# Set-up in another order: two modulation columns first, the second pair of x and the first mask cells loaded sooner, later weights prepared inside bodies 0 and 1

**Trace summary.** One profiled execution on the slowest core, in us unless ns is written; L12 is line 12 of the kernel. 1 busy time (PEld: TensorE's weight loads), 2 busy tenths in 40 slices (PEclk: granted clock), 3 DMA queues, 4 the chain that ended last, 5 costly groups with the idle time before them and its releaser, 6 DMA issues.

```text
span 641.7 us, 17325 instructions
## 1 busy us (share of the span) xinstructions
PE 622.9 (97%) x5580; PEld 539.4 (84%) x5580; DVE 506.9 (79%) x1116; ACT 479.6 (75%) x1722; POOL 290.7 (45%) x354
## 2 busy tenths in 40 slices
PE   7899999999999999999999999889998999999997
PEld 7778888888898888888888888779987888888886
DVE  4887887878788878778787887878866888888886
ACT  5887877877978878778779797758876656565653
POOL 4353444443443534444534434536654355445552
PEclk9999999999999999999999999999999999999999
DMA  7212011010110110110101102023342121222111
GB/s 237 66 31 52 12 48 42 19 44 17 44 44 8 44 49 12 44 39 21 44 13 48 44 1 63 15 62 98 111 137 66 50 65 40 64 65 65 33 34 34
DMA packets 54531, 32.50 MB, mean 51 GB/s; under 512 B 15185, under 2 KB 52321, under 8 KB 54497
## 3 DMA queue, kind: packets, MB, share of 16 engines
q1 hardware_dynamic: 52864, 27.85, 16.0%
q0 software_dynamic: 1632, 4.21, 2.1%
HBM read 25.74 MB, written 6.31 MB: 50 GB/s over the span
## 4 chain that ended last, share of the span: by engine, by line
PE 89%; DVE 5%; SPq 2%; ACT 2%; issue 1%; DMA 0%; ACTq 0%; DVEq 0%
PE banks L601 10%; PE banks L627 9%; PE banks L612 8%; PE banks L1893 7%; PE banks L572 6%; PE banks L576 4%; PE banks L573 4%; PE banks L1306 4%; PE banks L1865 3%; PE banks L585 3%; PE banks L1879 3%; PE banks L1853 2%; PE banks L648 2%; PE banks L587 2%; PE banks L586 2%; PE banks L649 2%
## 5 line engine op out<-in xcount | busy, mean ns | idle before, releaser
L518 POOL TENSOR_TENSOR late_blocks<-late_blocks,p_rsum 128x512 f32<-128x512 f32 x128 | 130.5, 1040 | 209.8 <-DVE p_rsum L934 209.8
L813 ACT ACTIVATE late_blocks<-banks,neg_max 128x128 f32<-128x128 f32 x512 | 182.4, 392 | 2.9 <-DVE neg_max L927 2.9
L813 ACT ACTIVATION_READ_ACCUMULATOR late_blocks<-banks,neg_max 128x1 f32 x512 | 119.5, 233 | 0.0
L791 ACT ACTIVATE wide<-banks 128x512 f32<-128x512 f32 x127 | 78.2, 617 | 39.2 <-PE banks L576 34.2
L947 DVE CAST oT_hi<-banks 128x512 fp32r<-128x512 f32 x60 | 41.5, 692 | 64.4 <-PE banks L627 64.4
L572 PE MATMUL banks<-xT_hi,w_qkv_hi 128*128 128x256 f32 x256 | 82.4, 322 | 1.7 <-DVE xT_lo L922 0.8
L927 DVE TENSOR_REDUCE neg_max<-banks 128x8 f32<-128x1024 f32 x64 | 77.2, 1206 | 1.2
L601 PE MATMUL banks<-wide 64*128 64x128 f32 x1024 | 74.4, 285 | 0.0
L576 PE MATMUL banks<-xT_hi,w_qkv_lo 128*128 128x256 f32 x256 | 71.7, 280 | 0.1
L573 PE MATMUL banks<-xT_lo,w_qkv_hi 128*128 128x256 f32 x256 | 71.5, 279 | 0.0
L601 PEld LDWEIGHTS banks<-wide 64*128 64x128 f32 x1024 | 62.1, 187 | 10.7 <-issue 7.8
(11 more groups left out here) (172 smaller groups left out, 1556.5 us busy)
## 6 DMA issues: line engine op xcount, KB each, us to landing
early<-in_mask SPq DMA_DIRECT2D x16, 220.0 KB
early<-in_mask SPq DMA_DIRECT2D x80, 44.0 KB
x_in<-in_x SPq DMA_DIRECT2D x16, 128.0 KB, 2.2
x_res<-in_x SPq DMA_DIRECT2D x16, 128.0 KB, 2.2
x_scratch<-x SPq DMA_DIRECT2D x16, 128.0 KB, 1.9
f_x_in<-x_scratch SPq DMA_DIRECT2D x16, 128.0 KB, 2.4
f_x_res<-x_scratch POOLq DMA_DIRECT2D x16, 128.0 KB, 2.8
x_scratch<-f_x POOLq DMA_DIRECT2D x16, 128.0 KB, 2.2
```

The source lines that it names most:

```text
L518: pool.tensor_tensor(p[:, par, heads, :], p[:, par, heads, :], p_rsum[:, par, heads].unsqueeze(2).broadcast_to([128, 4, T]), ALU.mult).the ...
L791: act.activation(dst, proj_ps[k % 2], ACT.Copy).then_inc(proj_saved[k % 2], 1)
L813: act.activation(p[:, par, m, :], s_ps[par][:, e, j, :], ACT.Exp, bias=neg_max[:, par, 4 * e + j:4 * e + j + 1], accum_out=p_sum[:, par, m ...
```

**Timings so far.**

- time, median of 3: 643.22 us (642.95 to 643.85)
- the profiled execution: 643.25 us, its span 641.7 us
- granted TensorE clock: 1.00
- TensorE busy: 622.9 us (97%)
- VectorE busy: 506.9 us (79%)
- ScalarE busy: 479.6 us (75%)
- GpSimd busy: 290.7 us (45%)
- engines on the chain that ended last: PE 89%, DVE 5%, SPq 2%, ACT 2%, issue 1%

**Computes.**

```python
# 32 sequences of 128 tokens x 128 features; 16 heads of 64
mod = silu(c) @ W_mod + b_mod                     # 6 columns of 128 per sequence
sh_msa, sc_msa, g_msa, sh_mlp, sc_mlp, g_mlp = split(mod, 6)
x = x + g_msa * attention(layernorm(x) * (1 + sc_msa) + sh_msa, W_qkv, W_out, b_out)
x = x + g_mlp * (gelu((layernorm(x) * (1 + sc_mlp) + sh_mlp) @ W1 + b1) @ W2 + b2)
# then graph attention over a mask [32, 128, 128, 11], of which cells [:, :, 0:20, :]
# and their transpose are used:
self_feat = concat([x, where(x.sum(-1) == 0, 0, c)]) @ W_self.T + b_self
label_bias = mask @ w_bias + b_bias ; allowed = mask.sum(-1) > 0
x = x + relu(self_feat + two graph attentions over self_feat, allowed and label_bias)
```

**Patch.**

- SyncE issues pair 0 of x ahead of the condition; W_mod is loaded in two parts, two columns first and four after the six QKV parts and pair 1 of x; W_self follows it. SyncE waits for the stored rows after it has issued the first mask cells, not before.
- TensorE makes two columns in front and the other four, and the condition's row product, after three quarters of the projections of pair 0. Their PSUM regions move. Four warm-up products fall away (ten to six).
- ScalarE casts QKV parts 4 and 5 between the first saves, and VectorE saves two of the first four projections. VectorE makes the statistics and the normalisation of pair 1 last in the set-up.
- w_out is cast in body 0 before the third softmax save and split at the end of body 0. w1 is cast at that place of body 1 and split at its end. The graph constants are set in body 1.

```diff
@@ -76,8 +76,9 @@
     rows = sb("rows_sb", [B, 128])
-    col_ps = g.bank[0][:, 0:6 * B].rearrange("p (j b) -> p j b", j=6)
-    row_ps = g.bank[1][0:B, 0:128]
+    first_col_ps = g.bank[0][:, 0:2 * B].rearrange("p (j b) -> p j b", j=2)
+    rest_col_ps = g.bank[2][:, 512:512 + 4 * B].rearrange("p (j b) -> p j b", j=4)
+    row_ps = g.bank[2][0:B, 640:768]
@@ -86,7 +87,7 @@
     cond_loaded = sem("cond_loaded")
-    wmod_loaded = sem("wmod_loaded")
+    wmod_loaded = [sem(f"wmod_loaded{n}") for n in range(2)]
     wself_loaded = sem("wself_loaded")
@@ -103,20 +104,26 @@
     COL_AT = (0, 1, 2, 3, 4, 6)
-    WARM, AWAKE = 10, 6
+    FIRST = 2
+    WARM, AWAKE = 6, 6
+
+    def col_ps(n):
+        return first_col_ps[:, n, :] if n < FIRST else rest_col_ps[:, n - FIRST, :]
...
-    def sync(sp):
-        sp.dma_start(w_mod[:], a["w_mod"].rearrange("p (j f) -> p j f", j=6)).then_inc(wmod_loaded, 16)
+    def sync(sp, load_next):
+        w_mod_d = a["w_mod"].rearrange("p (j f) -> p j f", j=6)
+        sp.dma_start(w_mod[:, 0:FIRST], w_mod_d[:, 0:FIRST]).then_inc(wmod_loaded[0], 16)
         sp.dma_start(b_modT[:], a["b_modT"]).then_inc(b_modT_loaded, 16)
...
                          a["w_qkv"][:, n * SPLIT:(n + 1) * SPLIT]).then_inc(wqkv_loaded[n], 16)
-            if n == ORDER[2]:
-                sp.dma_start(g.w_self[:],
-                             a["w_selfT"].rearrange("(j p) f -> p j f", j=2)).then_inc(wself_loaded, 16)
+        load_next(sp)
+        sp.dma_start(w_mod[:, FIRST:], w_mod_d[:, FIRST:]).then_inc(wmod_loaded[1], 16)
+        sp.dma_start(g.w_self[:],
+                     a["w_selfT"].rearrange("(j p) f -> p j f", j=2)).then_inc(wself_loaded, 16)
         sp.dma_start(w1_raw[:], a["w1"]).then_inc(w1_loaded, 16)
@@ -153,11 +160,18 @@
-        for n in ORDER:
-            act.wait_ge(wqkv_loaded[n], 16)
-            cols = slice(n * SPLIT, (n + 1) * SPLIT)
-            act.activation(g.wq_hi[:, cols], w_raw[:, cols], ACT.Copy,
-                           scale=QSCALE if n < 2 else 1.0).then_inc(hi_ready, 1)
+        for k in range(4):
+            cast(act, k)
+
+    def cast(act, k):
+
+        n = ORDER[k]
+        act.wait_ge(wqkv_loaded[n], 16)
+        cols = slice(n * SPLIT, (n + 1) * SPLIT)
+        act.activation(g.wq_hi[:, cols], w_raw[:, cols], ACT.Copy,
+                       scale=QSCALE if n < 2 else 1.0).then_inc(hi_ready, 1)
+
+    def cast_w1(act):
         act.wait_ge(w1_loaded, 16)
@@ -170,11 +184,15 @@
     def save_columns(dve, part):
-        dve.wait_ge(cols_ready, 1)
+        if part.start == 0:
+            dve.wait_ge(cols_ready, 1)
+        else:
+            dve.wait_ge(cols_ready, 2)
+            dve.wait_ge(rows_ready, 1)
         dve.wait_ge(b_modT_loaded, 16)
...
-            last = dve.tensor_scalar(g.modT[:, :, COL_AT[n]], col_ps[:, n, :], b_modT[:, j:j + 1],
+            last = dve.tensor_scalar(g.modT[:, :, COL_AT[n]], col_ps(n), b_modT[:, j:j + 1],
                                      float(n in (1, 3)), ALU.add, ALU.add)
@@ -219,9 +237,13 @@
         pe.wait_ge(silu_steps, 3)
-        pe.wait_ge(wmod_loaded, 16)
-        for n, j in enumerate(COL_OF):
-            last = pe.matmul(col_ps[:, n, :], w_mod[:, j, :], siluT[:], start=True, stop=True)
+        make_columns(pe, 0)
+
+    def make_columns(pe, rest):
+
+        pe.wait_ge(wmod_loaded[rest], 16)
+        for n, j in list(enumerate(COL_OF))[FIRST:] if rest else list(enumerate(COL_OF))[:FIRST]:
+            last = pe.matmul(col_ps(n), w_mod[:, j, :], siluT[:], start=True, stop=True)
         last.then_inc(cols_ready, 1)
@@ -232,15 +254,16 @@
-    def wait_columns(pe):
-        pe.wait_ge(cols_saved, 2)
+    def wait_columns(pe, count):
+        pe.wait_ge(cols_saved, count)
...
                     stay_awake=lambda pe: multiply_identity(pe, AWAKE), wait_first_columns=wait_first_columns,
-                    load_condition=load_condition)
+                    load_condition=load_condition, cast=cast, cast_w1=cast_w1,
+                    make_columns=lambda pe: make_columns(pe, 1))
@@ -484,17 +507,19 @@
+        load_x(sp, 0)
         setup.parts["load_condition"](sp)
-        load_x(sp, 0)
-        setup.sync(sp)
-        sp.wait_ge(xhat_ready, 2)
-        load_x(sp, 1)
-        setup.parts["wait_rows"](sp)
+        def load_next(sp):
+            sp.wait_ge(xhat_ready, 2)
+            load_x(sp, 1)
+
+        setup.sync(sp, load_next)
         load_residual(sp, 0)
...
         edges.parts["load"](sp, 0)
+        setup.parts["wait_rows"](sp)
         def last_body():
@@ -538,9 +563,9 @@
         graph.parts["mask_values"](pool)
+        normalise(0, 0)
         rstd_of(1)
         setup.parts["store_rows"](pool)
-        normalise(0, 0)
         def last_body():
@@ -635,7 +660,6 @@
                 pe.wait_ge(g.kept_loaded, KEPT * 16)
-                pe.wait_ge(g.w1_split, 1)
                 pe.wait_ge(w_out_split, 1)
@@ -746,6 +770,7 @@
             project_out(LAST)
+            pe.wait_ge(g.w1_split, 1)
             pe.wait_ge(exp_done, LAST * 32 + 24)
@@ -765,15 +790,15 @@
             project_qk(-1, k)
-        setup.parts["make_rows"](pe)
         project_qk(-1, QK1[0], parts=(2, 3))
-        setup.parts["wait_columns"](pe)
+        setup.parts["wait_columns"](pe, 1)
         scores(0, 0, -1, QK0)
         project_qk(-1, QK1[1])
+        setup.parts["make_columns"](pe)
+        setup.parts["make_rows"](pe)
         pe.wait_ge(g.part_split[4], 1)
...
-        pe.wait_ge(g.row_steps, 1)
         scores(0, 1, -1, QK0)
@@ -781,6 +806,8 @@
         project_v(-1, V1[0], 1, 0)
+        setup.parts["wait_columns"](pe, 2)
+        pe.wait_ge(g.row_steps, 1)
         run_bodies(pe, body, last_body)
@@ -820,9 +847,6 @@
             exps(i, 2, 0, 8)
-            if isinstance(i, int) and i == 0:
-                act.wait_ge(g.kept_loaded, KEPT * 16)
-                act.activation(g.w_out_hi[:], g.w_out_raw, ACT.Copy).then_inc(w_out_high, 1)
             edges.parts["cast"](act, i)
@@ -840,6 +864,11 @@
                 save_qk(i, QK1[0])
+            if isinstance(i, int) and i == 0:
+                act.wait_ge(g.kept_loaded, KEPT * 16)
+                act.activation(g.w_out_hi[:], g.w_out_raw, ACT.Copy).then_inc(w_out_high, 1)
+            if isinstance(i, int) and i == 1:
+                setup.parts["cast_w1"](act)
             save_turned(i, 2)
@@ -878,9 +907,14 @@
         setup.scalar(act)
-        for k in QK0 + QK1[:2]:
+        save_qk(-1, QK0[1])
+        setup.parts["cast"](act, 4)
+        save_qk(-1, QK0[3])
+        setup.parts["cast"](act, 5)
+        for k in QK1[:2]:
             save_qk(-1, k)
         exps(0, 0, 0, 8)
+        save_qk(-1, QK1[2])
         save_qk(-1, QK1[3])
@@ -988,14 +1022,13 @@
                 residual(i)
-            else:
-                split_w_out()
-                graph.parts["set_constants"](dve)
...
             edges.parts["sum_cells"](dve, i)
+            if isinstance(i, int) and i == 1:
+                graph.parts["set_constants"](dve)
             save_oT(i, 1)
@@ -1018,6 +1051,10 @@
                 ln_apply(i + 2)
+            if isinstance(i, int) and i == 0:
+                split_w_out()
+            if isinstance(i, int) and i == 1:
+                setup.parts["split_w1"](dve)
             save_oT(i, 3)
@@ -1073,32 +1110,33 @@
         part = setup.parts
-        part["make_silu"](dve)
+        save_first_qk = lambda k: save_first(k, qk[:, (QK0 + QK1).index(k)].rearrange("p w b t -> p (w b t)"))
         ln_moments(0)
...
         ln_aggregate()
+        part["make_silu"](dve)
         ln_apply(0)
...
         part["split"](dve, 0)
+        part["split"](dve, 2)
+        save_first_qk(QK0[0])
+        part["split"](dve, 3)
+        save_first_qk(QK0[2])
+        part["split"](dve, 4)
+        row_max(0, 0)
+        part["split"](dve, 5)
         part["save_columns"](dve, slice(2, 6))
-        for k in range(2, 4):
-            part["split"](dve, k)
         part["save_rows"](dve)
-        part["split"](dve, 4)
+        save_first(V0[0], v[:, 0, 0:512])
+        invert_sums(0, 0)
+        row_max(0, 1)
+        save_first(V0[1], v[:, 1, 0:512])
         ln_moments(1)
-        row_max(0, 0)
         dve.wait_ge(ln_stats_made, 6)
         ln_aggregate()
-        save_first(V0[0], v[:, 0, 0:512])
-        part["split"](dve, 5)
-        row_max(0, 1)
-        save_first(QK1[2], qk[:, (QK0 + QK1).index(QK1[2])].rearrange("p w b t -> p (w b t)"))
-        invert_sums(0, 0)
         ln_apply(1)
-        save_first(V0[1], v[:, 1, 0:512])
-        part["split_w1"](dve)
         run_bodies(dve, body, last_body)
```

**Estimate beforehand.** The prediction took TensorE to bound the kernel from about 40 us on, so an earlier start would carry to the end. It summed 3.1 + 1.0 - 0.8 = 3.3 us, for 639.9 us, between 638.6 and 641.8.

**Outcome.** Change in run time: -0.24%.

The changed kernel takes 641.75 us (median of 11, 641.19 to 643.15) beside 643.10 us for the kernel before (median of 11, 642.50 to 645.06). The ratio is 0.9976 with a 95% interval of 0.9968 to 0.9985: 1.0 to 2.1 us faster, 1.35 us between the medians. 3.3 us had been forecast.

A forecast was written before the change was run, and what follows sets the result against it.

The forecast's parts named there:

- TensorE is full from 40 us on, and a lead there reaches the end: From 40 us on: TensorE, busy 12.00 of 12.00 us to 52 us, carries any earlier start unchanged to the end.
- The first projection 0.5 us earlier: Set-up: x's first load ahead by one 0.40 us issue and a third of the modulation weights start projections 0.5 us earlier.
- First scores of body 0 near 21.3 us, 3.1 us early: Start of body 0: placing operations by their durations puts its first scores near 21.3 us instead of 24.40, gaining 3.1 us.
- Body 0 wins 1.0 us more, and loses 0.8: Body 0: about 1 us more won, about 0.8 lost to the moved cast and pair 1's later normalisation.
- 0.5 us of the w_out cast comes back: Body 0: the 0.95 us cast leaves the chain for a place where ScalarE waits about half; about 0.5 us may return.
- The load of pair 1 is issued 8 us sooner: SyncE's queue: x's second pair, loading from 14.81 us behind 24 issues, goes right behind the QKV weights, some 8 us sooner.
- The way in which it might not have been faster: Body 0: VectorE's single order delays TensorE, later bodies lose the start, 643.5 us; chances 0.11 within 0.2%, 0.04 slower.

**Why the prediction was right on the side and wrong on the size.**

Forecast: 639.9 us, 3.3 us faster, from "first scores of body 0 3.1 us earlier, plus 1.0 in body 0, minus 0.8 for the moved w_out cast and the late normalisation". Measured: 641.75 us, 1.35 us faster (1.0 to 2.1).

The step that failed is the first term, 3.1 us for the scores with which body 0 begins. They came 1.79 us earlier. The forecast had placed the operations by their durations and got 11.4 us from the first projection to those scores, which is less than TensorE's own work there. Its busy time in that stretch, before and after:

```profile
10.37:24.33 13.96, 11.82 (x92) 9.55 (x92) 9.94 (x24) 10.23 (x36) 5.58 (x12) 1.00 0.53 150
8.78:22.54 13.76, 13.27 (x102) 10.66 (x101) 9.99 (x20) 9.32 (x33) 5.18 (x10) 1.00 0.81 232
```

The old kernel had 2.14 us of idle time in it to win, and four columns of 0.91 us together had to be put in: with the start half a microsecond earlier that allows 0.5 + 2.1 - 0.9 = 1.7 us, not 3.1. Even by the idle time that the forecast had read (1.4 us from 10.4 to 22 us, 1.3 us from 22 to 30 us) no more than 0.5 + 2.7 - 0.9 = 2.3 us was possible. The measured lead is made up of 1.59 us of earlier start and 1.65 us of idle time (2.14 to 0.49), less 1.45 us of added busy time, of which the columns are 0.91.

The main cause of the gain is that the front has less to wait for: the first projection starts 1.6 us earlier in the traces, and two waits of TensorE are gone. They are these, in the kernel before:

```profile
13.24 0.39 PE L572 MATMUL banks<-xT_hi,w_qkv_hi 128*128 128x256 f32 x1 [0.82 <-ACT wide L791]
22.73 0.50 PE L585 MATMUL banks<-w_qkv_hi,xT_hi 128*128 128x512 f32 x1 [1.21 <-DVE wide L1073]
```

In the first, ScalarE cast w1 ahead of its first save; in the second, VectorE's queue stood still for pair 1 of x, whose load had been issued behind 24 others. With only that load issued sooner and the w1 work moved to body 1, the old kernel had a ratio of 0.9985 (0.9974 to 0.9997), some two thirds of the gain of the whole change (0.9976), and the two waits were 1.25 us shorter together. With the load alone it had 0.9999, because w1's load moved behind it; the w1 move alone was not tried. In the other direction, the changed kernel with all six columns made in front again had 0.9993 (0.9983 to 1.0002), so by the times the early two-column start carries a large part too. The parts don't add up to the whole, and their shares stay open.

What still holds the gain back is the place of pair 1's statistics, rstd and normalisation: last in VectorE's set-up, and so in front of body 0's first row maximum. With them moved into VectorE's idle time before (and GpSimd's rstd of pair 1 ahead of its first scaling of the softmax), the changed kernel took 640.27 us, 2.7 us under the kernel before, and the third scores of body 0 started 1.1 us earlier.

Point by point:

- "TensorE is full from 40 us on, and a lead there reaches the end": right but for body 1. The lead was 1.93 us at 46 us and 1.70 at 404. It lost 0.21 us in body 1, which the sum had not held: the graph constants, moved there, stand in VectorE's way ahead of the high and low parts of the attention's output. With w1's cast and split moved to body 1 but the constants left in body 0, the lead lost 0.03 us at that place. The chain of the kernel after has them:

```profile
58.15 2.13 DVE g_v_block L1732 x4
60.28 0.07 DVE g_q_bias L1734
60.35 0.20 DVE g_b_sum L1735
```

- "The first projection 0.5 us earlier": undersized, it was 1.59 us (8.78 for 10.37). Both times scatter: 8.17 to 8.26 us in three other traces with the new front, 9.70 and 10.66 us in two with the old one. The first low-part product, which waits for a split of the weights, scatters less (9.89 to 9.93 us in three of the four traces with the new front): where the first projection started at 8.21 and 8.26 us, TensorE then waited 1.21 and 1.14 us for that split. Loading x first, making its statistics ahead of silu, and a third of the modulation weights came together there, and their shares weren't measured.
- "First scores of body 0 near 21.3 us, 3.1 us early": the step that failed. They started at 22.54 us, 13.76 us behind the first projection in place of 11.4. TensorE idled 0.49 us of these, so waits explain at most a small part: the first low-part split of the weights took 1.59 us, more than twice its usual 0.68, and TensorE waited 0.34 us for it, and the next two pairs of projections started a little late, each for its bank (11.42 and 13.17 us). From 14.1 to 22 us TensorE was busy for 7.90 of 7.90 us, 1.24 of them for the columns and the row product that used to be made ahead of the set-up's first scores.
- "Body 0 wins 1.0 us more, and loses 0.8": the net was about right, the terms were not. Its lead went from 1.79 to 1.93 us, 0.14 net. The late normalisation took 1.1 us where 0.8 had been put down for it and the w_out cast together, so the gross win was about 1.2; which of the moved operations gives it was not taken apart.
- "0.5 us of the w_out cast comes back": wrong here, as in the new order its place makes no difference while VectorE holds the chain. With the cast alone put back where it had been, the changed kernel took 641.73 us. In the old kernel it was on the chain; a row of the chain before isn't a saving in an order where something else holds the chain.
- "The load of pair 1 is issued 8 us sooner": it was 9.0 us (5.85 for 14.81 us), and worthless in the new order. With that load put back behind the kept weights the changed kernel took 641.75 us, because the statistics that need it start only at 22.5 us.
- The way in which it might not have been faster, VectorE's single order making TensorE wait for the late normalisation, is what happened in body 0. It was priced as a rare case that takes all of the gain; it took 1.1 us, against the 1.7 that the bodies kept.

**What to carry to other kernels.**

A start that is found by placing operations has to be held against the busy time of the fullest engine in the same stretch: a lead can't exceed its idle time there, plus the earlier start, less the work that is put in. Here that bound, with the start that was forecast, was 1.7 us, and the placement said 3.1. When a change reorders a set-up, follow the busiest helper engine's queue through the first iteration behind it, one operation after the other: what is put "last in the set-up" stands first in front of iteration 0. Loads and their consumers must be judged together: an early load gives nothing to a late consumer, and it delays the loads behind it, which here fed a cast ahead of everything. And a queue that is planned by single durations needs the pairs checked that run at the same time on VectorE and GpSimd.

**What the runs showed of the hardware.**

VectorE's 128x512 split of the weights (two inputs and an output in SBUF) took 681 ns as a rule, and 1,586 ns for the first one after the change. Its group in the kernel after (least, median, greatest ns):

```profile
L215 DVE SCALAR_TENSOR_TENSOR w_qkv_lo<-early,w_qkv_hi x5: 681/681/1586, 8.3 to 16.4; 128x512 fp32r<-128x512 f32 x5
```

It started at 8.25 us, while GpSimd's own split ran:

```profile
8.02 1.27 POOL L224 TENSOR_TENSOR w_qkv_lo<-early,w_qkv_hi 128x512 fp32r<-128x512 f32 x1 [2.83 <-ACT w_qkv_hi L171]
```

GpSimd ended at 9.29 us, VectorE 0.55 us later. At half speed beside GpSimd it would have been done after about 1.2 us (an estimate: 1.04 us at half speed, and the 0.16 us that is left of 0.68), so this is a wait and then most of the usual duration. In the kernel before the two overlapped by 0.06 us only, GpSimd's from 9.03 to 10.30 and VectorE's from 10.24 us. It goes the other way round as well. In the run with the w_out cast put back, VectorE's first split started at 8.03 us, ahead of GpSimd's, and took 0.68 us; GpSimd's took 1.55 us in place of 1.27, and VectorE's second had to wait for it (VectorE, GpSimd, VectorE):

```profile
8.03 0.68 DVE L215 SCALAR_TENSOR_TENSOR w_qkv_lo<-early,w_qkv_hi 128x512 fp32r<-128x512 f32 x1
8.29 1.55 POOL L224 TENSOR_TENSOR w_qkv_lo<-early,w_qkv_hi 128x512 fp32r<-128x512 f32 x1 [3.07 <-ACT w_qkv_hi L171]
8.95 1.44 DVE L215 SCALAR_TENSOR_TENSOR w_qkv_lo<-early,w_qkv_hi 128x512 fp32r<-128x512 f32 x1 [0.24 <-ACT w_qkv_hi L171]
```

Again VectorE was done 0.55 us behind GpSimd (10.39 and 9.84 us). The set-up's first scores came 0.34 us earlier in that execution. The constants show it too: the four 120x32 copies took 0.48 us together in body 0 of the kernel before and 2.22 us in body 1 of the kernel after, where one of the four took 1,930 ns and the others about 190. GpSimd's weighing of the cells ran beside them (VectorE's timeline, then GpSimd's):

```profile
58.06 2.22 DVE L1732 COPY g_v_block<-g_v_mask 120x32 f32<-120x32 f32 x4
```

```profile
58.23 2.00 POOL L320 TENSOR_TENSOR early<-early,w_bias_sb 128x880 f32<-128x880 f32 x1 [0.62 <-DVE edge_sums L315]
```

The Trainium skill, page "SBUF — State Buffer", section "Who interferes with whom", says that VectorE and GpSimd hold a shared pair of ports as an exclusive lock, so that the second to issue "fully blocks" until the first ends, with two SBUF inputs or in a two-port mode. By that rule the long split and the long copy are waits for GpSimd, and the traces agree: 1,586 ns is the 1.04 us left of GpSimd's split and 0.55 more, and the copies end at 60.28 us, just behind GpSimd's 60.23. That the copies ran in a two-port mode isn't shown by the trace itself.

Two smaller things. The six idle-time products (twelve records) of TensorE took 2.76 us from 6.36 us on in the profiled execution of the changed kernel, 0.23 us each record, and 1.50 us from 8.04 us on in that of the kernel before, 0.125 us each, while the granted clock of both stretches reads 1.00. It doesn't belong to the new order: in three other traces with the same front they took 1.50 us.

And all these kernels scatter by 2 to 3 us on one chip: the kernel before 642.50 to 645.06 us in eleven executions, the kernel after 641.19 to 643.15 in eleven, the old kernel with the early load and w1 moved 641.33 to 644.14 in twelve. For differences under a microsecond the trace of one execution and the median can disagree by as much as the effect.
